# Seven more state inputs turned by TensorE, a TensorE start on products of ones, and a new order of all engines

### What is the reference?

```python
xz = jnp.einsum('btd,ed->bte', x, in_proj_w)
xi, z = jnp.split(xz, 2, axis=-1)
xc = _silu(conv(xi) + conv_b)              # four taps along the tokens
dt_lo, Bp, Cp = jnp.split(jnp.einsum('bti,ei->bte', xc, x_proj_w), [DT_RANK, DT_RANK + D_STATE], axis=-1)
dt = jax.nn.softplus(jnp.einsum('btr,ir->bti', dt_lo, dt_proj_w) + dt_proj_b)
A = -jnp.exp(A_log)
def step(h, inp):
    dt_t, B_t, C_t, x_t = inp
    dA = jnp.exp(dt_t[..., None] * A[None])
    dBx = dt_t[..., None] * B_t[:, None, :] * x_t[..., None]
    h = dA * h + dBx
    return (h, jnp.sum(h * C_t[:, None, :], axis=-1))
...
x = x + mamba(layernorm(x))
x = x + attention_experts(layernorm(x))
x = x + linear_attention(layernorm(x))
x = x + attention_experts(layernorm(x))
```

### Which lines change?

TURNED grows from 20 to 27 of the 32 states: states 2, 5, 11 and 14 of m0 and 1, 7 and 13 of m1 join it, so seven `b` and seven `bx` steps go and seven `bu` and seven `but` steps come. The ones are written by VectorE's first instruction, and TensorE starts on 26 bf16 products of ones with ones, into a bank that is overwritten later, in place of two fp32 products that waited for the first weights to load. The orders of all four engines are new, and some work changes its engine: in the first attention of sequence 0 a `qk` and a `pv` multiply go from GpSimd to VectorE (a0.qk:0, a0.pv:1) and one sum over products goes from VectorE to TensorE (a0.score:3); four more additions of state pairs are on GpSimd (m0.y:2, m1.y:4, m1.y:6, m1.y:12). In the later layers some gated expert products and sums are dealt out differently. The plans are cut here to the Mamba layer and the first attention.

```diff
@@ -31,7 +31,7 @@
 SPAN = TOK // 2
 SLOTS = 4
 C_SLOTS = 4
-TURNED = {0: (3, 4, 6, 7, 9, 10, 12, 13, 15), 1: (0, 2, 3, 5, 6, 8, 9, 11, 12, 14, 15)}
+TURNED = {0: (2, 3, 4, 5, 6, 7, 9, 10, 11, 12, 13, 14, 15), 1: (0, 1, 2, 3, 5, 6, 7, 8, 9, 11, 12, 13, 14, 15)}
 LN_EPS, RMS_EPS = 1e-5, 1e-6
 SCALE = float(HD) ** -0.5
 
@@ -39,66 +39,66 @@
 
 
 POOL_PLAN = """
-m0.rstd m1.rstd m0.pick m1.taps:0 m1.taps:1 m0.w:0 m0.w:1 m0.w:2 m0.w:3 m0.w:4 m0.w:5 m0.y:4 m0.w:6 m0.w:7 m0.w:8
-m1.u:1 m0.w:9 m0.w:10 m0.w:11 m0.y:10 m0.w:12 m0.w:13 m0.w:14 m0.w:15 m1.w:0 m1.w:1 m1.y:0 m1.w:2 a0.rstd m1.w:3
-m1.w:4 m1.w:5 m1.w:6 a0.rstd_ln a0.qk:0 m1.w:7 m1.w:8 a0.qk:3 m1.w:9 m1.w:10 m1.w:11 a0.pv:0 a0.pv:1 a0.pv:3 m1.w:12
...
+m0.rstd m1.rstd m0.pick m1.taps:0 m1.taps:1 m0.w:0 m0.w:1 m0.w:2 m0.w:3 m0.y:2 m0.w:4 m0.w:5 m0.y:4 m0.w:6 m0.w:7
+m0.w:8 m0.w:9 m1.u:1 m0.w:10 m0.w:11 m0.y:10 m0.w:12 m0.w:13 m0.w:14 m0.w:15 m1.w:0 m1.w:1 m1.y:0 m1.w:2 a0.rstd
+m1.w:3 m1.w:4 m1.w:5 m1.y:4 m1.w:6 m1.w:7 a0.rstd_ln m1.y:6 m1.w:8 m1.w:9 m1.w:10 a0.qk:3 m1.w:11 a0.pv:0 m1.w:12
+m1.w:13 m1.y:12 a0.pv:3 m1.w:14 m1.w:15 a0.xx1 a0.rstd2 a0.share:0 a0.share:1 a1.rstd a1.rstd_ln a0.share:2 a0.share:5
...
 """
 VECTOR_PLAN = """
-m0.norm m0.taps m0.weights m1.norm m0.taps1 m0.xc:0 m0.xc:1 m0.rows m0.bc m0.z:0 m0.z:1 m0.bc_low m0.s:0 m0.s:1
-m0.dt:0 m0.dt:1 m0.u:0 m0.u:1 m0.bx:0 m0.scan:0 m0.bx:1 m0.scan:1 m1.xc:0 m0.bx:2 m0.scan:2 m1.xc:1 m0.scan:3 m1.z:0
-m0.scan:4 m0.bx:5 m0.scan:5 m0.rows_low m1.z:1 m0.scan:6 m1.bc m0.scan:7 m0.bx:8 m0.scan:8 m1.s:0 m1.s:1 m0.scan:9
-m1.dt:0 m1.u:0 m1.dt:1 m0.scan:10 m0.bx:11 m0.scan:11 m0.scan:12 m0.scan:13 m0.bx:14 m0.scan:14 m1.bc_low m0.scan:15
-m1.scan:0 m1.bx:1 m1.scan:1 m0.gate m1.scan:2 m1.scan:3 a0.norm m1.bx:4 m1.scan:4 m1.scan:5 m1.scan:6 m1.bx:7
-m1.scan:7 a0.qk:1 m1.scan:8 a0.qk:2 m1.scan:9 m1.bx:10 a0.shift:0 m1.scan:10 a0.score:1 a0.shift:1 m1.scan:11
-a0.score:2 a0.shift:2 a0.score:3 a0.shift:3 m1.scan:12 a0.pv:2 m1.bx:13 m1.scan:13 a0.sum:1 a0.sum:3 a0.total a0.o
-m1.scan:14 m1.scan:15 m1.gate a0.norm2 a0.logits a0.gate a0.gated:0 a1.norm a0.gated:3 a0.gated:4 a0.gated:5
...
+m0.norm m0.taps m0.weights m1.norm m0.taps1 m0.xc:0 m0.xc:1 m0.rows m0.bc m0.bc_low m0.s:0 m0.s:1 m1.xc:0 m0.z:0
+m0.z:1 m0.dt:0 m0.u:0 m0.dt:1 m0.u:1 m0.bx:0 m0.scan:0 m0.bx:1 m0.scan:1 m1.xc:1 m0.scan:2 m1.z:0 m0.scan:3 m1.z:1
+m0.scan:4 m0.scan:5 m1.bc m0.scan:6 m0.scan:7 m0.bx:8 m0.scan:8 m1.s:0 m1.s:1 m0.scan:9 m1.dt:0 m0.scan:10 m1.dt:1
+m1.u:0 m0.scan:11 m0.scan:12 m0.scan:13 m0.scan:14 m1.bc_low m0.scan:15 m1.scan:0 m1.scan:1 m0.gate m1.scan:2
+m1.scan:3 a0.norm m1.bx:4 m1.scan:4 m1.scan:5 m0.rows_low m1.scan:6 m1.scan:7 a0.qk:0 a0.qk:1 m1.scan:8 m1.scan:9
+a0.shift:0 m1.bx:10 m1.scan:10 a0.qk:2 m1.scan:11 a0.score:1 a0.shift:1 a0.score:2 a0.shift:2 m1.scan:12 m1.scan:13
+a0.shift:3 a0.pv:1 a0.pv:2 m1.scan:14 a0.total a0.sum:1 a0.sum:3 a0.o m1.scan:15 m1.gate a0.norm2 a0.logits a0.gate
...
 """
 SCALAR_PLAN = """
-m0.nrm m0.nT m0.tap m0.rates m0.rows_hi m1.nrm m0.conv:0 m1.nT m0.conv:1 m0.z:0 m1.tap:0 m0.dt_low m0.bc m0.z:1
-m0.abs:0 m0.bc_mid m0.abs:1 m0.exp:0 m0.exp:1 m0.s2:0 m0.s2:1 m1.tap:1 m0.bt m0.decay:0 m0.ut:0 m0.decay:1 m0.decay:2
-m1.conv:0 m1.conv:1 m0.ut:1 m0.bu:3 m0.bu:4 m0.decay:3 m1.z:0 m0.decay:4 m0.rows_mid m0.decay:5 m0.bu:6 m0.bu:7
-m0.decay:6 m1.z:1 m0.bu:9 m0.decay:7 m1.dt_low m1.bc m0.bu:10 m0.decay:8 m1.abs:0 m1.exp:0 m1.abs:1 m1.exp:1
-m0.decay:9 m1.s2:0 m1.s2:1 m0.decay:10 m0.decay:11 m0.bu:12 m0.bu:13 m1.bc_mid m1.bt m1.ut:0 m1.ut:1 m0.decay:12
-m0.decay:13 m0.decay:14 m0.bu:15 m0.decay:15 m1.bu:0 m1.bu:2 m1.decay:0 m1.decay:1 m1.bu:3 m1.decay:2 m1.decay:3
-m1.bu:5 m0.xa m1.decay:4 m1.decay:5 m1.bu:6 a0.scaled m1.decay:6 m1.bu:8 m1.bu:9 m0.gains a0.hT m1.decay:7 a0.lat a0.q
-a0.k m1.decay:8 m1.bu:11 m1.decay:9 m1.decay:10 m1.decay:11 m1.decay:12 a0.nrm a0.prob:0 a0.prob:1 a0.v m1.bu:12
-m1.bu:14 m1.bu:15 a0.prob:2 a0.prob:3 m1.decay:13 m1.decay:14 m1.decay:15 a0.oT a0.x1 a0.squares a0.x1T a0.gate m1.xa
...
+m0.nrm m0.nT m0.tap m0.rows_hi m1.nrm m0.conv:0 m1.nT m0.conv:1 m0.rates m1.tap:0 m0.dt_low m0.bc m0.z:0 m0.z:1
+m0.bc_mid m0.abs:0 m0.abs:1 m0.exp:0 m0.exp:1 m1.conv:0 m0.s2:0 m0.s2:1 m1.z:0 m0.bt m1.tap:1 m0.ut:0 m0.decay:0
+m0.ut:1 m0.bu:2 m0.decay:1 m0.decay:2 m1.conv:1 m0.bu:3 m0.decay:3 m0.bu:4 m1.z:1 m0.bu:5 m0.decay:4 m0.bu:6
+m0.decay:5 m0.bu:7 m1.bc m1.dt_low m0.decay:6 m0.decay:7 m0.bu:9 m1.abs:0 m1.exp:0 m0.decay:8 m1.abs:1 m0.decay:9
+m1.exp:1 m0.bu:10 m1.s2:0 m0.decay:10 m0.bu:11 m1.s2:1 m0.decay:11 m0.decay:12 m0.bu:12 m1.bt m1.bc_mid m0.bu:13
+m1.ut:0 m1.ut:1 m0.decay:13 m0.bu:14 m0.bu:15 m0.decay:14 m0.decay:15 m1.bu:0 m1.decay:0 m1.bu:1 m1.bu:2 m1.decay:1
+m1.decay:2 m1.bu:3 m0.rows_mid m1.decay:3 m1.decay:4 m0.xa m1.bu:5 m1.bu:6 m1.decay:5 a0.scaled m0.gains m1.bu:7 a0.hT
+m1.decay:6 m1.decay:7 a0.lat m1.bu:8 a0.q a0.k m1.bu:9 m1.decay:8 m1.decay:9 a0.nrm m1.bu:11 m1.decay:10 m1.decay:11
+m1.decay:12 m1.bu:12 a0.prob:0 m1.bu:13 m1.bu:14 a0.v m1.decay:13 m1.decay:14 a0.prob:1 a0.prob:2 m1.bu:15 m1.decay:15
...
 """
 TENSOR_PLAN = """
-m0.turn m0.bias:0 m0.xi m0.conv:0 m1.turn m0.z:0 m1.xi:0 m0.xp m0.z:1 m0.dt:0 m0.dt:1 m1.xi:1 m0.b:0 m0.bt m0.ut:0
-m0.ut:1 m0.b:1 m0.skip m0.b:2 m0.y:0 m1.z:0 m0.but:3 m0.but:4 m0.y:1 m0.b:5 m0.y:2 m1.z:1 m0.but:6 m0.y:3 m1.xp
-m0.but:7 m1.dt:0 m1.dt:1 m0.b:8 m0.y:5 m0.but:9 m0.y:6 m0.b:11 m0.y:7 m0.but:10 m0.y:8 m1.bt m1.ut:0 m1.ut:1 m0.y:9
-m0.but:12 m0.but:13 m1.skip m0.b:14 m0.y:11 m0.but:15 m0.y:12 m1.but:0 m0.y:13 m1.b:1 m0.y:14 m0.y:15 m1.but:2
-m1.but:3 m0.out m1.b:4 m1.y:1 m1.y:2 m1.but:5 m1.but:6 a0.turn m1.y:3 m1.y:4 m1.b:7 a0.lat a0.q a0.k m1.but:8 m1.but:9
-m1.y:5 m1.y:6 m1.b:10 a0.score:0 m1.but:11 m1.y:7 m1.y:8 m1.y:9 a0.v m1.b:13 m1.y:10 m1.but:12 m1.y:11 a0.sum:0
-a0.sum:2 m1.but:14 m1.but:15 m1.y:12 m1.y:13 a0.o a0.base1 a0.proj m1.y:14 a0.x1turn m1.y:15 a0.logits a0.expert:0
...
+m0.turn m0.bias:0 m0.xi m0.conv:0 m1.turn m0.z:0 m1.xi:0 m0.xp m0.z:1 m0.dt:0 m0.dt:1 m1.xi:1 m1.z:0 m0.b:0 m0.bt
+m0.ut:0 m0.ut:1 m0.b:1 m0.skip m0.but:2 m0.y:0 m0.but:3 m1.z:1 m0.y:1 m0.but:4 m0.but:5 m1.xp m0.y:3 m0.but:6 m0.but:7
+m1.dt:0 m1.dt:1 m0.b:8 m0.y:5 m0.but:9 m0.y:6 m0.but:10 m0.y:7 m0.y:8 m0.y:9 m0.but:11 m1.bt m0.but:12 m1.ut:0 m1.ut:1
+m0.but:13 m1.skip m0.but:14 m0.y:11 m0.but:15 m0.y:12 m0.y:13 m1.but:0 m1.but:1 m0.y:14 m0.y:15 m1.but:2 m1.but:3
+m0.out m1.b:4 m1.y:1 m1.y:2 m1.but:5 m1.but:6 a0.turn m1.y:3 a0.lat a0.q m1.but:7 a0.k m1.y:5 m1.but:8 m1.but:9
+a0.score:0 m1.b:10 m1.y:7 m1.y:8 m1.but:11 m1.y:9 m1.y:10 m1.but:12 m1.but:13 a0.v m1.y:11 a0.score:3 m1.but:14
+a0.sum:0 a0.sum:2 m1.but:15 m1.y:13 m1.y:14 a0.o a0.base1 a0.proj a0.x1turn m1.y:15 a0.logits a0.expert:0 m1.out
...
 """
 
 
@@ -697,12 +697,14 @@
         @block.vector
         def _(dve):
 
+            dve.memset(ones[:, :], 1.0).then_inc(s_ones.sem, 1)
             for s in seqs:
                 dve.memset(s.m_nT[:, 0:CONV - 1], 0.0)
                 dve.memset(s.dt_lo[96:P, :], 1.0)
                 dve.memset(s.latT[LAT:LAT + 1, :], 1.0)
             for h in range(HALVES):
-                dve.memset(d_a[:, :, h, 0:1], 0.0)
+                ins = dve.memset(d_a[:, :, h, 0:1], 0.0)
+            ins.then_inc(s_ones.sem, 1)
             for s in seqs:
                 for n, eps in enumerate((LN_EPS, RMS_EPS, RMS_EPS * LN_EPS / (1.0 + RMS_EPS))):
                     dve.memset(s.mv[:, :, 2 + n:3 + n], eps)
@@ -710,7 +712,6 @@
             dve.memset(minus_rest[0:32, :], 0.0)
             dve.memset(minus_rest[32:64, :], -1.0)
             dve.memset(minus_rest[64:96, :], -1.0)
-            dve.memset(ones[:, :], 1.0).then_inc(s_ones.sem, 1)
 
             def taps(b):
 
@@ -1086,7 +1087,7 @@
                     act.activation(s.z_t[:, h, :], bank[:, s.z_bank[h], :], ACT.Tanh, scale=0.5).then_inc(s_zt.sem, 1)
                 if step == "dt_low":
                     act.wait_ge(s_xp.sem, s_xp.at(b))
-                    act.wait_ge(s_ones.sem, 1)
+                    act.wait_ge(s_ones.sem, 2)
                     act.activation(s.dt_lo[96:96 + RANK, :], bank[96:96 + RANK, s.xp_bank, :], ACT.Copy) \
                         .then_inc(s_dtl.sem, 1)
                 if step == "bc":
@@ -1241,7 +1242,6 @@
 
         @block.tensor
         def _(pe):
-            pe.wait_ge(s_early.sem, 16)
             pe.wait_ge(s_ones.sem, 1)
 
             def mm(out, lhsT, rhs, start=True, stop=True):
@@ -1264,8 +1264,10 @@
                 mm(bank[:, b, :], ones[:, 0:P], row[name][:, None, :].broadcast_to([96, TILES, D]), start, False)
 
 
-            for _ in range(2):
-                mm(bank[:, bx_bank, :], ident, in_w[:, 0:TOK])
+            for _ in range(26):
+                mm(bank[:, bx_bank, :], ones[:, 0:P], ones[:, :])
+            pe.wait_ge(s_early.sem, 16)
+            pe.wait_ge(s_ones.sem, 2)
 
             def mamba(b, s, step, k):
                 low, high = s.low, s.high
```

(53 more changed lines are left out.)

9 lines of the change are left out of this document (added).

### Where does the old version spend its time?

The page is one execution under the profiler, slowest core; times in us unless marked ns, Lnnn a source line. Parts: engine busy times, 40 slices in busy tenths (PEclk is TensorE's granted clock), DMA queues, the critical chain, the costliest instruction groups (busy, mean ns, idle before and its releaser), DMA issues. The chain is left out here.

```text
span 329.3 us, 4245 instructions; the slowest of 8 cores (323.5 to 329.3 us)
## 1 busy us (share of the span) xinstructions
PE 272.7 (83%) x1420; PEld 188.1 (57%) x1420; DVE 256.6 (78%) x397; ACT 187.0 (57%) x434; POOL 224.7 (68%) x135
## 2 busy tenths in 40 slices
...
GB/s 130 248 2 108 25 32 84 77 64 32 76 85 100 61 86 48 64 82 17 0 0 2 1 0 2 0 0 3 0 0 2 0 0 3 0 3 0 3 0 64
DMA packets 8341, 12.37 MB, mean 38 GB/s; under 512 B 950, under 2 KB 3638, under 8 KB 8192
## 3 DMA queue, kind: packets, MB, share of 16 engines
...
## 5 line engine op out<-in xcount | busy, mean ns | idle before, releaser
L650 POOL TENSOR_TENSOR weighed<-hs,c_sb 128x1024 f32<-128x1024 f32 x32 | 76.9, 2412 | 17.3 <-DVE hs L845 10.6
L1248 PE MATMUL bank<-q_arena,early 128*128 128x128 f32 (+2 forms) x446 | 85.0, 344 | 3.8 <-POOL q_arena L546 2.3
L845 DVE TENSOR_TENSOR_SCAN hs<-d_a,bank 128x1024 f32<-128x1024 f32 x32 | 72.7, 2280 | 4.9 <-PE bank L1371 2.2
L1248 PEld LDWEIGHTS bank<-q_arena,early 128*128 128x128 f32 x446 | 63.3, 195 | 17.3 <-issue 6.0
L1248 PE MATMUL bank<-weighed,early 128*128 128x512 f32 x116 | 58.0, 628 | 7.7 <-POOL weighed L650 5.7
L1124 ACT ACTIVATE d_a<-q_arena,middle 128x511 f32<-128x511 f32 x64 | 42.2, 711 | 20.7 <-DVE hs L845 20.7
L1248 PEld LDWEIGHTS bank<-late,q_arena 128*128 128x128 f32 x388 | 48.1, 197 | 6.1 <-issue 2.1
L1248 PE MATMUL bank<-late,q_arena 128*128 128x128 f32 (+1 forms) x388 | 50.0, 281 | 1.6 <-DVE q_arena L891 1.2
L1248 PEld LDWEIGHTS bank<-weighed,early 128*128 128x128 f32 x116 | 20.7, 193 | 29.1 <-issue 18.3
L692 POOL TENSOR_TENSOR q_arena<-q_arena 128x512 f32<-128x512 f32 x22 | 27.9, 1269 | 8.4 <-DVE q_arena L1010 6.3
L1142 ACT ACTIVATE b_u<-q_arena 128x256 f32<-128x256 f32 x80 | 33.2, 494 | 0.0
...
## 6 DMA issues: line engine op xcount, KB each, us to landing
...
```

The lines of the kernel that those rows point to most:

```text
L650: pool.tensor_tensor(weighed[:, k % 2, :, :], hs[:, k % 2, :, :], c_sb[:, k % C_SLOTS, None, :].broadcast_to([P, HALVES, TOK]), ALU.mult) \
L845: dve.tensor_tensor_scan(hs[:, k % 2, :, :].rearrange("p h t -> p (h t)"), d_a[:, k % 2, :, :].rearrange("p h t -> p (h t)"), input_of(g). ...
L1248: return pe.matmul(out, lhsT, rhs, start=start, stop=stop)
```

### What were the times without the change?

| | before |
|---|---|
| time, median of 3 | 330.95 us (330.88 to 332.02) |
| the profiled execution | 331.16 us, span of its slowest core 329.3 us |
| TensorE busy | 272.7 us (83%) |
| VectorE busy | 256.6 us (78%) |
| GpSimd busy | 224.7 us (68%) |
| ScalarE busy | 187.0 us (57%) |
| 32 scans on VectorE | 72.7 us, 2280 ns each |
| 32 multiplies by C on GpSimd | 76.9 us, 2412 ns each |
| sums over products on VectorE (L934) | 2286 ns each |

### Faster or slower?

New time over old: 0.9959, so close to no change.

The changed kernel took 330.70 us (median of 20 runs), the kernel before 331.99 us (20 runs, timed again beside it): a ratio of 0.9959, 95% interval 0.9943 to 0.9975. That is 1.3 us, where about 8 were forecast. In the profiled execution the slowest core's span is 330.6 us; the cores lie between 322.9 and 330.6 us, before between 323.5 and 329.3.

A forecast was written before the change was run, and what follows sets the result against it. The prediction took TensorE's half speed at the start and VectorE's pace from about 39 to 170 us as the bounds: 331 - 3 - 6.3 + 1.5 = 323.2. It predicted 323.0 us, range 317.5 to 328.5.

The forecast's parts named there:

- 3 at the start: Before the first scan: faster TensorE halves the input product and four taps, 4.3 us less, of which 3 us reach the scan.
- 4.8 in the scans: Mamba scans: 6.3 us less on VectorE, with 1.5 us taken off for ScalarE, 4.8 us of gain.
- 6.3 us of VectorE work less: About 39 to 170 us: seven input multiplies (8.6 us) and one sum (2.29) leave VectorE, two attention multiplies (4.6) come.
- 1.5 taken off: First sequence's scans: new states cost ScalarE 13.8 us and it is busy 19.00 of 20 us, so 1.5 us less gain.
- nothing in the later layers: Later layers, dealt anew: put at nothing, plus or minus 3 us.
- VectorE sets the pace of the scans: From about 39 to 170 us VectorE was taken to set the pace and the stage's end; 6.3 us less on it.
- VectorE's 19.53 busy us of 20 (98%): VectorE's busy time in a stretch called typical of about 39 to 170 us, given as showing that it sets the pace.
- The rival that I had put at 334 us: First sequence: late turned inputs from ScalarE and TensorE delay four scans about 2 us each; about 334 us; slower given 0.06.

### Why was the prediction wrong?

The forecast added up to 7.8 us less (331 to 323.2): 3 at the start, 4.8 in the scans (6.3 us of VectorE work less, 1.5 taken off because ScalarE is nearly full too), nothing in the later layers. Measured were 1.3. The direction was right, but not by the mechanism: the scans, which were to give most, lost 1.0 us, the start gave 1.3, and the later layers, put at nothing, gave 0.9. The step that failed is "VectorE sets the pace of the scans, so less work on it is that much less time, but for 1.5 us".

**Main cause: in the scans the freed time turned into idle time and into longer instructions.** From the first scan to the start of the last one, both sequences together, took 126.9 us before and 128.0 after in the mean of the cores. The work itself fell as forecast and more: without the time by which some steps ran long, VectorE was busy 119.8 us there before and 112.5 after, 7.3 us less. But its idle time rose by 5.7 us, from 6.0 to 11.6, and the steps that ran long took 2.6 us more. So the 1.5 us taken off for the other engines was too little by some 4 us, and the longer steps were not in the sum at all. In sequence 0 alone: 6.6 us less work, 4.8 us more idle time, 2.6 us more in long steps, 0.8 us longer.

*Steps of VectorE that stand while GpSimd reads SBUF.* The softplus of sequence 1 (the function that makes dt) is worked out in VectorE steps of 128x512 elements between the scans of sequence 0, while GpSimd multiplies states by C. VectorE's and GpSimd's timelines on the slowest core of the changed kernel (start, us):

```profile
69.28 3.44 DVE L810 SCALAR_TENSOR_TENSOR q_arena<-q_arena 128x512 f32<-128x512 f32 x2
72.65 2.27 DVE L846 TENSOR_TENSOR_SCAN hs<-d_a,bank 128x1024 f32<-128x1024 f32 x1
74.85 0.66 DVE L815 SCALAR_TENSOR_TENSOR q_arena<-q_arena 128x512 f32<-128x512 f32 x1
75.54 2.72 DVE L817 SCALAR_TENSOR_TENSOR q_arena<-q_arena 128x512 f32<-128x512 f32 x1
78.30 0.69 DVE L819 SCALAR_TENSOR_TENSOR q_arena<-bank,q_arena 128x512 f32<-128x512 f32 x1
```

```profile
69.76 2.42 POOL L650 TENSOR_TENSOR weighed<-hs,c_sb 128x1024 f32<-128x1024 f32 x1 [0.49 <-PE bank L1248]
...
75.00 2.71 POOL L650 TENSOR_TENSOR weighed<-hs,c_sb 128x1024 f32<-128x1024 f32 x1 [2.82 <-PE bank L1248]
```

L817 begins at 75.54, inside a GpSimd multiply that ends at 77.71, and ends 0.55 us after it, at 78.26. The pair of L810 steps ends 0.54 us after the multiply of 69.76. Such a step shows as busy time, not as a wait, so no table of waits tells of it; the mean of a group does. The scan of 72.65, which reads one operand from PSUM (`bank`), runs its usual 2.27 us, and L819, one operand from PSUM as well, its 0.69. The fastest core of the changed kernel shows the other order, VectorE's timeline and then GpSimd's:

```profile
70.28 0.67 DVE L815 SCALAR_TENSOR_TENSOR q_arena<-q_arena 128x512 f32<-128x512 f32 x1
70.99 0.69 DVE L817 SCALAR_TENSOR_TENSOR q_arena<-q_arena 128x512 f32<-128x512 f32 x1
```

```profile
71.11 2.79 POOL L650 TENSOR_TENSOR weighed<-hs,c_sb 128x1024 f32<-128x1024 f32 x1 [0.70 <-PE bank L1248]
```

Here VectorE began 0.12 us earlier and kept its 0.69 us, and GpSimd's multiply took 2.79 in place of 2.37. Whoever comes second waits. The Trainium skill says so in "SBUF — State Buffer", section "SBUF: two separate sides": a VectorE operation with two SBUF inputs and a GpSimd operation that reads SBUF compete for a port pair that the first of them holds for its whole instruction. The trace agrees, with 2.72 us against 0.69 for the loser. The traces of all nine kernels bear it out: in the scans of sequence 0, of the 128x512 steps that began inside a GpSimd multiply or addition with at least 0.7 us left of it, all 69 with both operands in SBUF ran over 0.8 us, and all 80 with one in PSUM kept their time; and all 273 of GpSimd's multiplies by C that began inside such a step with 0.3 us left of it took 2.52 us or more, for 2.36 in the median of the others. Before the change the softplus steps cost 1.2 us over their undisturbed time in the mean of the cores (0 to 3.5); after it 3.8 (0 to 5.3).

That this is a cause, and not a trace of something else, two more kernels show, the changed one and the one before, in which six softplus instructions of sequence 1 read one operand from PSUM in place of SBUF; shapes and waits are the same, the softplus itself is left out. VectorE's timeline of the changed one in this form, one core, with GpSimd's behind it:

```profile
70.28 0.67 DVE L820 SCALAR_TENSOR_TENSOR q_arena<-bank,q_arena 128x512 f32<-128x512 f32 x1
70.98 0.69 DVE L822 SCALAR_TENSOR_TENSOR q_arena<-bank,q_arena 128x512 f32<-128x512 f32 x1
71.70 0.69 DVE L829 SCALAR_TENSOR_TENSOR q_arena<-bank,q_arena 128x512 f32<-128x512 f32 x1
```

```profile
70.88 2.37 POOL L650 TENSOR_TENSOR weighed<-hs,c_sb 128x1024 f32<-128x1024 f32 x1 [1.28 <-PE bank L1258]
```

The two engines overlap and neither is longer. In this form the changed kernel took 328.00 us and the kernel before 331.45: the same change is worth 3.4 us without the collisions (some 1 us either way, by the intervals) and 1.3 with them. The scans of sequence 0 took 1.2 us less after the change without the collisions and 0.8 more with them. So the collisions took about 2 us of the gain there, and less than half of what the sum had too much.

*Waits for the other engines.* Without the collisions the scans of sequence 0 still fell by 1.2 us alone (57.6 to 56.4) where 6.5 us of work, 4.9 of it four input multiplies, had left VectorE. The scans' own line from 38 to 98 us, on a core of the kernel before and on one of the changed kernel, both with operands in PSUM (idle time and its releasers at the end):

```profile
L855 DVE TENSOR_TENSOR_SCAN hs<-d_a,bank 128x1024 f32<-128x1024 f32 x17 | 38.7, 2282 | 2.4 <-POOL weighed L650 1.6 <-PE bank L1381 0.5
```

```profile
L856 DVE TENSOR_TENSOR_SCAN hs<-d_a,bank 128x1024 f32<-128x1024 f32 x18 | 41.0, 2283 | 8.4 <-POOL weighed L650 3.6 <-PE bank L1383 2.4 <-ACT d_a L1135 2.2
```

The freed time is there as idle time, 8.4 us for 2.4, split over three engines: GpSimd's multiplies, TensorE's turned inputs and ScalarE's decays. ScalarE above all had no room: on the same two cores, from the first scan to the first one of sequence 1 (length, then busy time of TensorE, its weight loads, VectorE, ScalarE, GpSimd, then the granted clock and DMA):

```profile
37.26:94.32 57.06, 46.29 (x167) 23.41 (x166) 53.95 (x38) 49.93 (x99) 43.54 (x19) 0.95 0.22 65
```

```profile
36.92:93.11 56.19, 50.41 (x188) 28.86 (x188) 47.58 (x33) 55.24 (x113) 46.76 (x21) 0.87 0.30 63
```

It is busy 55.24 of 56.19 us after the change. Yet no one engine is the limit: with ScalarE's part of the new inputs cut by half or more, in the kernel without collisions, the scans of sequence 0 fell by 0.8 us only and the waits moved to GpSimd. With four of the new states back on VectorE's multiply in the changed kernel, its 4.9 us more made them only 2.2 us longer. What the next limit is in detail stays open. The forecast had read VectorE's 19.53 busy us of 20 (98%) as typical; from 80 to 100 us of the same core it was 16.40, behind GpSimd's 17.90.

In sequence 1 I had counted on 1.4 us less (three input multiplies out, two attention multiplies in, one sum out). A step of 1.08 us (rows_low) had also moved there in the new order, which I had not counted; VectorE's work fell by 0.65 us and the stretch grew by 0.2. On the four cores whose granted clock stayed at 1.00 there it took 67.9 us (68.2 before, at 1.00 on all eight), on the four at 0.98 69.0; what is cause and what effect is not shown.

**The rival that I had put at 334 us was nearer the mechanism than the sum**: freed VectorE time turning into waits for turned inputs. It happened, but mostly as waits for GpSimd: in the scans of sequence 0 VectorE's idle time for it rose from 1.4 to 4.6 us, that for TensorE's turned inputs from 1.0 to 1.6, that for ScalarE from 0.1 to 1.5. It ate the gain there without turning the whole change into a loss.

**The start: right mechanism, size too large.** I took 3 us from one core's timeline, the slowest, where TensorE reached its faster pace only during the convolution (its weight loads came 0.85 us apart until 17.8 us, 0.43 from 18.5 on). Over all cores of the kernel before, the convolution ended at 15.5 to 16.8 us on four and at 19.2 to 20.6 us on the other four; after the change at 15.6 to 16.5 on all eight. So half of the cores had nothing to gain: the first scan started at 37.4 us in their mean and at 40.1 on the other four, and starts at 37.5 over all eight after the change. For a late core the 3 us were nearly right (2.7); in the mean it is 1.3. The working was loose as well: by the timeline the input product and the taps took 7.4 us (12.51 to 19.92), not 8.7. With the new start alone, in the kernel before, the time was 332.85 us, ratio 1.0002: 1.7 us at the first scan on the cores counted, given back by longer softplus steps in the scans of sequence 0. The new order took one more such step out just before the first scan: a multiply with both operands in SBUF (L822 of the kernel before) ran 1.76 us in place of 0.69 beside a GpSimd multiply on all eight cores, and on none after the change; with the new start alone it stayed long.

**The later layers** I had put at nothing, plus or minus 3 us; they gave 0.9, and no run here shows why.
